# Top-2 experts of a hybrid image block: dense over all tokens, or on gathered token tiles

## What was changed

The gate phase no longer writes `cw`. It ranks each pair of token and chosen expert within its expert by matrix products with a triangle of ones, gives every expert a whole number of tiles of 128 pairs (79 tiles in all, the most that 9,216 pairs can need), and lists for each tile which rows to read (`from`), where to write (`to`) and which expert owns it (`own`): 72 steps of two one-hot matrices and one product. The tokens are transposed and stored as rows (`xt`). The expert phase takes tile by tile: an indirect DMA issued by GpSimd gathers 128 rows of 1 KB, they are transposed, go through one expert (whose weights TensorE addresses by a register loaded from `own`), and are scattered to `y2` by a second indirect DMA. In the products the tokens are now the stationary side, and the weights move: 512 columns up, 256 down. When all is scattered, a last loop reads both rows of every token, weighs and adds them, transposes them back and adds the residual, which has been loaded to `acc`. The expert loop is unrolled. The raw weight buffers are two instead of three, GpSimd sets 128 constants of `iota` instead of 8, and the biases are a product with a one-hot matrix.

```diff
+            for n in range(PAIRS_T):
                 sp.wait_ge(moved, n + 1)
-                sp.dma_start(P["cw"][:, n * 512:n * 512 + 512], cw_t[n % 2][:, :]).then_inc(stored[n % 2], 16)
+                sp.dma_start(P["xt"][1 + n * 256:1 + n * 256 + 256, :].rearrange("(a p) c -> p a c", p=128), xt[n % 2][:, :, :]).then_inc(stored[n % 2], 16)
...
+            pe.wait_ge(one_done, 3)
+            for c in range(2):
+                v = one[:, c, :, :].rearrange("p j e -> p (j e)")
+                pe.matmul(ps_c[:, c, 0:KB * E], keep["ones"][:, :], v, start=True, stop=True)
+                mm = pe.matmul(ps_r[:, c, 0:KB * E], tri[:, :], v, start=True, stop=True)
+            mm.then_inc(count_full, 1)
+            for n in range(JC):
+                pe.wait_ge(hot_done, 2 * n + 2)
+                mm = pe.matmul(ps_i[:, 0:TILES], hot_r[n % 2][:, :], hot_q[n % 2][:, :], start=n == 0, stop=n == JC - 1)
+                mm.then_inc(listed, 1)
...
+            act.wait_ge(rows_here, 64)
+            act.activation(we["rows"][:, :], rows[:, :], ACT.Copy).then_inc(rows_cut, 1)
+            for n in range(2 * E):
+                cut(n)
+            act.wait_ge(step_done, 3)
+            act.activation(dif[:, :, :], dif[:, :, :], ACT.Exp).then_inc(ex_done, 1)
+            act.activation(ex2[:, :, :], dif2[:, :, :], ACT.Exp).then_inc(ex_done, 1)
+            for n in range(PAIRS_T):
+                move(n)
...
+            dve.wait_ge(step_done, 5)
+            dve.wait_ge(const_done, 5)
+            eight = iota[:, 0:E].unsqueeze(1).to_broadcast([128, KB, E])
+            for c in range(2):
+                dve.tensor_tensor(one[:, c, :, :], eight, wide(pick[:, :, c:c + 1]), ALU.is_equal).then_inc(one_done, 1)
...
+            dve.wait_ge(count_full, 2)
+            for c in range(2):
+                last = dve.tensor_copy(tot[:, :, c, :], ps_c[:, c, 0:KB * E].rearrange("p (j e) -> p e j", e=E))
+            last.then_inc(rank_done, 1)
+            dve.wait_ge(rank_done, 1)
+            flat = lambda x: x[:, :, :, :].rearrange("p e c j -> p (e c j)")
+            dve.tensor_tensor_scan(flat(run), flat(mask), flat(tot), 0.0, ALU.mult, ALU.add).then_inc(rank_done, 1)
...
+            for n in range(JC):
+                if n >= 2:
+                    dve.wait_ge(listed, n - 1)
+                dve.tensor_scalar(hot_r[n % 2][:, :], iota[:, :], rt[:, n:n + 1], None, ALU.is_equal).then_inc(hot_done, 1)
+                dve.tensor_scalar(hot_q[n % 2][:, :], iota[:, 0:TILES], qt[:, n:n + 1], name[:, n:n + 1], ALU.is_equal, ALU.mult).then_inc(hot_done, 1)
...
+        ring = lambda name, n, shape, dt=F32: [s.sb(f"{name}{i}", shape, dt) for i in range(n)]
+        XR, YR = 3, 3
+        xg, yo = ring("xg", XR, [128, C]), ring("yo", YR, [128, C])
+        x_hi, x_lo = ring("x_hi", 2, [128, 2, 128], F32R), ring("x_lo", 2, [128, 2, 128], F32R)
+        sel = ring("sel", 3, [BROWS, 128], F32R)
+        g = ring("g", 2, [128, HF])
+        h_hi, h_lo = ring("h_hi", 2, [128, HB, 128], F32R), ring("h_lo", 2, [128, HB, 128], F32R)
+        yb = ring("yb", 2, [128, 2, TT // 128, C])
+        ps_x, ps_h, ps_t, ps_y = ([s.ps(f"{n}{i}", [128, 512]) for i in range(2)] for n in ("ps_x", "ps_h", "ps_t", "ps_y"))
...
+        @block.gpsimd
+        def _(pool):
+            def gather(i):
+                if i >= XR:
+                    pool.wait_ge(x_turned, i - XR + 1)
+                pool.indirect_dma_start(xg[i % XR][:, :], None, P["xt"], bass.IndirectOffsetOnAxis(we["from"][:, i:i + 1], 0)).then_inc(came[i % XR], 16)
+
+            def choose(i):
+                if i >= 3:
+                    pool.wait_ge(down_done, i - 2)
+                pool.tensor_copy(sel[i % 3][:, :], we["sel"][:, i:i + 1].to_broadcast([BROWS, 128])).then_inc(sel_done, 1)
+
+            def scatter(i):
+                pool.wait_ge(y_moved, i + 1)
+                pool.indirect_dma_start(P["y2"], bass.IndirectOffsetOnAxis(we["to"][:, i:i + 1], 0), yo[i % YR][:, :], None).then_inc(sent[i % YR], 16)
+
+            for i in range(2):
+                gather(i)
+            choose(0)
+            for i in range(TILES):
+                if i + 2 < TILES:
+                    gather(i + 2)
+                if i + 1 < TILES:
+                    choose(i + 1)
+                if i >= 2:
+                    scatter(i - 2)
+            scatter(TILES - 2)
+            scatter(TILES - 1)
...
+            for t in range(NTT):
+                sp.dma_start(acc[:, :, t * TT:t * TT + TT], P["x2"][t]).then_inc(acc_here, 16)
+            for k in range(YR):
+                sp.wait_ge(sent[k], 16 * ((TILES + YR - 1 - k) // YR))
+
+            def load(t):
+                if t >= 2:
+                    sp.wait_ge(both_done, BL * (t - 1))
+                for c in range(2):
+                    at = 1 + FAR * c + t * TT
+                    sp.dma_start(yb[t % 2][:, c, :, :], P["y2"][at:at + TT, :].rearrange("(a p) n -> p a n", p=128)).then_inc(y_here[t % 2], 16)
+
+            load(0)
+            for t in range(NTT):
+                if t + 1 < NTT:
+                    load(t + 1)
+                sp.wait_ge(out_done, t + 1)
+                b, n = divmod(t, TPI)
+                sp.dma_start(ov[b, :, :, n * TT:n * TT + TT], acc[:, :, t * TT:t * TT + TT]).then_inc(out_gone, 16)
+            sp.wait_ge(out_gone, 16 * NTT)
...
+            def turn_x(i):
+                pe.wait_ge(came[i % XR], 16 * (i // XR + 1))
+                if i >= 2:
+                    pe.wait_ge(xl_done, i - 1)
                 for h in range(2):
+                    mm = pe.transpose(ps_x[i % 2][:, h * 128:h * 128 + 128], xg[i % XR][:, h * 128:h * 128 + 128], keep["ident"][:, :])
+                mm.then_inc(x_turned, 1)
+
+            def up(i, e):
+                pe.wait_ge(sel_done, i + 1)
+                if i >= 2:
+                    pe.wait_ge(g_done, i - 1)
+                o = ps_h[i % 2][:, :]
+                pe.matmul(o, sel[i % 3][:, :], we["rows"][:, 0:HF], start=True, stop=False)
+                pe.wait_ge(xl_done, i + 1)
+                for h in range(2):
+                    w_hi = we["w1_hi"][:, bass.ds(e * (2 * HF) + h * HF, HF)]
+                    w_lo = we["w1_lo"][:, bass.ds(e * (2 * HF) + h * HF, HF)]
+                    pe.matmul(o, x_hi[i % 2][:, h, :], w_lo, start=False, stop=False)
+                    pe.matmul(o, x_lo[i % 2][:, h, :], w_hi, start=False, stop=False)
+                    mm = pe.matmul(o, x_hi[i % 2][:, h, :], w_hi, start=False, stop=h == 1)
+                mm.then_inc(up_done, 1)
+
+            def turn_h(i):
+                pe.wait_ge(g_done, i + 1)
+                if i >= 2:
+                    pe.wait_ge(hl_done, i - 1)
+                for b in range(HB):
+                    mm = pe.transpose(ps_t[i % 2][:, b * 128:b * 128 + 128], g[i % 2][:, b * 128:b * 128 + 128], keep["ident"][:, :])
+                mm.then_inc(h_turned, 1)
+
+            def down(i, e):
+                if i >= 2:
+                    pe.wait_ge(y_moved, i - 1)
+                o = ps_y[i % 2][:, 0:C]
+                pe.matmul(o, sel[i % 3][:, :], we["rows"][:, HF:HF + C], start=True, stop=False)
+                pe.wait_ge(hl_done, i + 1)
+                for b in range(HB):
+                    w_hi = we["w2_hi"][:, bass.ds(e * (HB * C) + b * C, C)]
+                    w_lo = we["w2_lo"][:, bass.ds(e * (HB * C) + b * C, C)]
+                    pe.matmul(o, h_hi[i % 2][:, b, :], w_lo, start=False, stop=False)
+                    pe.matmul(o, h_lo[i % 2][:, b, :], w_hi, start=False, stop=False)
+                    mm = pe.matmul(o, h_hi[i % 2][:, b, :], w_hi, start=False, stop=b == HB - 1)
+                mm.then_inc(down_done, 1)
+
+            turn_x(0)
+            before = None
+            for i in range(TILES):
+                e = pe.value_load(we["own"][0:1, i:i + 1], min_val=0, max_val=E - 1)
+                up(i, e)
+                if i + 1 < TILES:
+                    turn_x(i + 1)
+                if i:
+                    down(i - 1, before)
+                turn_h(i)
+                before = e
+            down(TILES - 1, before)
+            for t in range(NTT):
+                pe.wait_ge(both_done, BL * t + BL)
+                if t >= 2:
+                    pe.wait_ge(out_done, t - 1)
+                for h in range(2):
+                    o = (ps_x if h == 0 else ps_h)[t % 2]
+                    for a in range(BL):
+                        mm = pe.transpose(o[:, a * 128:a * 128 + 128], yb[t % 2][:, 0, a, h * 128:h * 128 + 128], keep["ident"][:, :])
+                mm.then_inc(back_done, 1)
...
+            def cut_x(i):
+                act.wait_ge(x_turned, i + 1)
+                if i >= 2:
+                    act.wait_ge(up_done, i - 1)
+                act.activation(x_hi[i % 2][:, :, :].rearrange("p a b -> p (a b)"), ps_x[i % 2][:, 0:C], ACT.Copy).then_inc(xh_done, 1)
+
+            cut_x(0)
+            for i in range(TILES):
```

(247 more changed lines are left out.)

155 lines of the change are left out of this document (70 added, 85 removed).

## The program it belongs to

```python
def _L1_ffn_ref(x, gate_w, gate_b, W1, b1, W2, b2):
    ...
    logits = xf @ gate_w + gate_b
    probs = jax.nn.softmax(logits, axis=-1)
    top2_vals, top2_idx = jax.lax.top_k(probs, 2)
    cw = jnp.zeros((N, Ee), dtype=xf.dtype).at[jnp.arange(N)[:, None], top2_idx].add(top2_vals)

    def step(acc, params):
        w1, bb1, w2, bb2, we = params
        h = jax.nn.gelu(xf @ w1 + bb1, approximate=False)
        y = h @ w2 + bb2
        return (acc + we[:, None] * y, None)
    out, _ = jax.lax.scan(step, jnp.zeros_like(xf), (W1, b1, W2, b2, cw.T))
...
t = t + _L1_attn_ref(_ln_t(t))
t = t + _L1_ffn_ref(_ln_t(t), L1_ffn_gate_w, L1_ffn_gate_b, L1_ffn_W1, L1_ffn_b1, L1_ffn_W2, L1_ffn_b2)
```

## The kernel as it stood

| what | us |
|---|---|
| time, median of 3 runs | 7052.55 (7045.46 to 7058.17) |
| the profiled execution: its own time | 7028.07 |
| the profiled execution: its span | 7026.3 |
| gate phase, from the first load of the gate's weights to the last transpose | 5933.9 to 6002.3 |
| expert phase, to the end of the span | from there to 7026.3 |
| TensorE busy, over the span | 5914.1 (84%) |

### Profiler output for the unedited kernel

The page is one execution under the profiler, slowest core; times in us unless marked ns, Lnnn a source line. Parts: engine busy times, 40 slices in busy tenths (PEclk is TensorE's granted clock), DMA queues, the critical chain, the costliest instruction groups (busy, mean ns, idle before and its releaser), DMA issues. The chain is left out here.

```text
span 7026.3 us, 91657 instructions
## 1 busy us (share of the span) xinstructions
PE 5914.1 (84%) x25080; PEld 4029.2 (57%) x25080; DVE 4434.9 (63%) x4277; ACT 4132.7 (59%) x8464; POOL 4339.4 (62%) x2753
## 2 busy tenths in 40 slices
PE   5666649999898999989899996557999996899999
PEld 2222225555555555555555553236999983688888
DVE  1555559999999999999999997733111124322222
ACT  2556558888787877878787884453222223343433
POOL 0333349999999999999999995401444441433333
PEclk6888869999999999999999998778999996899999
DMA  3443347777777777777777776620000002000000
GB/s 76 130 150 132 144 163 244 249 247 246 240 247 240 247 248 240 247 241 249 239 246 247 247 248 225 208 84 27 0 0 0 0 7 80 26 10 10 10 10 10
DMA packets 413334, 1038.98 MB, mean 148 GB/s; under 512 B 98712, under 2 KB 124944, under 8 KB 408280
## 3 DMA queue, kind: packets, MB, share of 16 engines
q1 hardware_dynamic: 409048, 1029.17, 45.1%
q10 hardware_dynamic: 3840, 4.72, 0.3%
HBM read 863.71 MB, written 170.02 MB: 147 GB/s over the span
## 5 line engine op out<-in xcount | busy, mean ns | idle before, releaser
L852 POOL TENSOR_TENSOR scan_hc<-scan_h,scan_c_rep 128x768 f32<-128x768 f32 x1536 | 2745.1, 1826 | 277.5 <-PE scan_ps_y L683 218.8
L683 PE MATMUL scan_ps_y<-scan_hc,keep_ident 128*128 128x512 f32 (+1 forms) x6144 | 2221.4, 489 | 21.6 <-ACT scan_y L718 21.6
L817 DVE TENSOR_TENSOR_SCAN scan_h<-scan_da,scan_h,scan_ps_p 128x768 f32<-128x768 f32 x896 | 1573.2, 1794 | 0.0
L683 PEld LDWEIGHTS scan_ps_y<-scan_hc,keep_ident 128*128 128x128 f32 x6144 | 1069.7, 191 | 824.2 <-issue 740.0
L774 ACT ACTIVATE scan_da<-scan_dd,layer_a_neg 128x768 f32<-128x768 f32 x1344 | 1209.0, 925 | 194.5 <-DVE scan_h L817 190.3
L735 ACT ACTIVATE scan_warm<-scan_du_t 128x128 f32<-128x128 f32 x4032 | 1242.8, 388 | 2.3 <-PE scan_ps_p L674 1.8
L1194 POOL TENSOR_TENSOR attn_e_lo<-attn_e,attn_e_hi 128x384 fp32r<-128x384 f32 x432 | 438.3, 1015 | 762.6 <-DVE attn_e_hi L1185 762.6
L1568 POOL TENSOR_TENSOR moe_h_lo<-moe_hg,moe_h_hi 128x384 fp32r<-128x384 f32 x384 | 393.9, 1027 | 634.5 <-ACT moe_h_hi L1544 634.5
L817 DVE TENSOR_TENSOR_SCAN scan_h<-scan_da,scan_ps_p 128x768 f32<-128x768 f32 x448 | 760.6, 1733 | 2.0 <-ACT scan_da L774 2.0
L796 DVE TENSOR_TENSOR scan_ps_p<-scan_ps_p,scan_dd 128x768 f32<-128x768 f32 x672 | 634.4, 944 | 133.0 <-PE scan_ps_p L666 132.7
L1584 DVE TENSOR_TENSOR moe_hg<-moe_hg,moe_ps_w 128x384 f32<-128x384 f32 x384 | 212.8, 554 | 702.0 <-ACT moe_hg L1550 537.0
(11 more groups left out here) (220 smaller groups left out, 9601.9 us busy)
## 6 DMA issues: line engine op xcount, KB each, us to landing
scan_c_rep<-bc_dram SPq DMA_DIRECT2D x1536, 384.0 KB, 4.2
dd_dram<-delta_dd SPq DMA_DIRECT2D x96, 768.0 KB, 3.4
scan_dd<-dd_dram SPq DMA_DIRECT2D x96, 768.0 KB, 5.6
scan_b_rep<-bc_dram SPq DMA_DIRECT2D x192, 384.0 KB, 4.8
y_dram<-scan_y SPq DMA_DIRECT2D x96, 384.0 KB, 4.5
merge_y<-y_dram SPq DMA_DIRECT2D x32, 1152.0 KB, 10.6
delta_pad<-xn_dram SPq DMA_DIRECT2D x16, 576.0 KB, 29.1
xs_dram<-delta_xs SPq DMA_DIRECT2D x8, 1152.0 KB, 26.4
```

Of the source, the lines that this page charges most:

```text
L683: mm = pe.matmul(ps_y[:, lo:hi], keep["ident"][:, :], hc[t % HR][:, lo:hi], start=n == 0, stop=n == N - 1)
L817: dve.tensor_tensor_scan(view(h[n]), view(x), view(y), start, ALU.mult, ALU.add).then_inc(scan_done, 1)
L852: pool.tensor_tensor(hc[t % HR][:, :], h[t % N][:, :], c_rep[t % CR][:, :], ALU.mult).then_inc(hc_done, 1)
```

## Forecast, written ahead of the run

TensorE was taken to bound the expert phase. Replacing 1,024 + 68 us (experts, gate) by 185 + 418 + 66 (gate, experts, last loop) saves 423 us, giving 6,630 us, range 6,500 to 6,800.

## On the chip

Faster: a run takes 6.7% less time than it did.

The median falls from 7049.01 to 6575.95 us, 473 us less; the ratio is 0.9332, 95% interval 0.9310 to 0.9354.

| part | before, us | after, us |
|---|---|---|
| all ahead of the gate's first load | 5933.9 | 5947.8 |
| gate phase, to the experts' first operation on TensorE | 75 | 157 |
| experts, to the start of the last scatter (before: to the end) | 1017 | 371 |
| last loop | none | 101 |

The account below looks back on a forecast made before the run.

Parts of the forecast that it names:

- The main cause: Expert phase: 1,024 us for eight experts on every token, TensorE-bound; the change keeps about a quarter of those products.
- The forecast's rival: Expert phase: chain not overlapped or GpSimd held, 11 us a tile, 870 us for 79, time about 7,090; slower given 0.05.
- Products of a tile: Expert tile on TensorE: 7 products of 512 columns, 1.6 us, and 13 of 256, 1.6 us; with transposes 4.1 us.
- six transposes: Expert tile on TensorE: six transposes at 0.144 us each, 0.9 us a tile.
- 1.1 us more a tile: Expert tile: allowance for two unpriced indirect transfers on GpSimd and TensorE's register load and addresses, raising 4.1 to 5.2 us.
- 5.2 us a tile: Expert phase: estimated time of each tile, 411 us for 79 tiles, plus 7 us to fill.
- The gate phase, 185 us: Gate phase grows to 185 us instead of 68: splits 60, moves 35, VectorE operations 35, one-hot steps 50.
- The order: Gate phase: 16 weight splits, then ScalarE's token moves, then counting behind the moves, then 72 one-hot steps.
- The moves: Gate phase: ScalarE moves the transposed tokens only after the 16 weight splits, about 35 us.
- the counting: Gate phase: waits behind the moves, then some dozen VectorE operations, about 35 us.
- the 2.6 us of the row: Gate phase: profile-row time pricing the counting's VectorE operations, taken as up to 2.6 us and more each.
- The last loop, 14 MB at 213 GB/s: Loop after the final scatter: moves 14 MB at 213 GB/s, 66 us, in the open.

## Review

### Why the prediction was right, and which of its steps missed

The main cause is as forecast: the experts' work on TensorE shrinks to the chosen tokens. The part fell from 1017 to 371 us. Before, in a window of 500 us, TensorE ran 2,398 products and was busy 96% of the time; after, it is busy 360 of 360 us, 4.62 us for each of 79 tiles of 128 pairs of token and expert. That this work sets the tile is shown by that and by leaving out, of the three products of high and low parts that make one, the two with low parts: it took 101 of 360 us out of the tiles. Plain transfers in place of the indirect ones left the time at 6577.3 us against 6575.9. The forecast's rival, a tile of 11 us in a chain that isn't overlapped or behind a GpSimd held by indirect transfers, did not come: GpSimd was busy 49 of 100 us.

The total of 6,630 us (range 6,500 to 6,800) was 54 us above the measured 6,576. Its terms missed on both sides: the gate phase came out 35 us shorter than forecast, the experts 40 us shorter, the last loop 35 us longer. That the first and the last cancel is luck.

- *Products of a tile, scaled from products of 384 columns, and six transposes, to 4.1 us.* This step failed. It priced the two bias products by columns alone, and they have 40 rows among products of 128. With the same products padded to 128 rows a tile took 3.82 us, with 40 rows 4.62 us: 0.80 us a tile, 62 us, were missing from the sum. The transposes were priced too high, which hid some of it: at 0.9 us a tile, where the padded kernel's starts leave them 0.5.
- *1.1 us more a tile for indirect transfers and register addresses, an estimate.* Also wrong, the other way. With the expert of each tile, and so the addresses, known beforehand a tile took 0.02 us less, with plain transfers no less. So 5.2 us a tile was forecast and 4.62 measured, 46 us less over 79 tiles.
- *The gate phase, 185 us, with 7 us to fill the experts.* It took 157 us with the fill. The order was right: weights split (to 6009 us), tokens moved (to 6035), pairs counted (6037 to 6047), 72 one-hot steps (about 48 us). The moves were forecast at 35 us and took 26, the counting at 35 and took 10: by the traces, the 2.6 us of the row it was priced by is not that operation's own price (see the last section).
- *The last loop, 14 MB at 213 GB/s, 66 us.* It took 101 us. A rate seen elsewhere was used without asking whether loads overlap; here each load waits behind a store that waits for the work on the load before it. With the stores issued by another engine the loop took 68 us at 250 to 267 GB/s, and the kernel's time fell to 6548.2 us.

Of the 646 us that the experts gave up, the gate and the last loop took back 82 + 101.

### What to carry to other kernels

Price a skipped computation by its stage, and add the stages that sorting and joining bring: here more than a quarter of the gain (183 of 646 us) went there. Work on a saturated TensorE is not only columns; look at the distances between starts and at the idle time of the weight loads, since the busy share stayed at 100% while products of 40 rows cost their neighbours. Before a transfer rate seen elsewhere is used for a loop, ask whether its loads are issued before the work on the last one ends: here the loop moved 145 GB/s without that, and 250 to 267 with it.

### What the runs showed of the hardware

Two products of 40 rows among products of 128 rows cost 0.80 us a tile beyond what the same products padded to 128 rows cost, with no instruction added or taken away. The traces show where: with 40 rows the weight loads of the products behind them start with these products (6301.53 and 6301.54; 6303.66 and 6303.66), padded they start 0.23 and 0.12 us ahead, and the idle time ahead of the loads in question fell from 61.8 to 6.7 us. The Trainium skill's page "TensorEngine Tiling (Array Packing)", section "Tiling Modes", says that a change of the tiling mode drains TensorE. The 0.80 us agree in direction; that the 40 rows are such a change is not shown by a run.

Some of VectorE's operations stretch while GpSimd works. The same comparison, 128 x 288, in the kernel before and after:

```profile
5982.71 2.60 DVE L1434 TENSOR_TENSOR gate_cw<-gate_iota,gate_pick 128x288 f32<-128x288 f32 x1
```

```profile
5993.43 0.83 DVE L1497 TENSOR_TENSOR gate_one<-gate_iota,gate_pick 128x288 f32<-128x288 f32 x2
```

Before, GpSimd was splitting weights without a pause, 2.4 us each; after, the two comparisons (0.83 us together) fell into a gap between two splits. Not every operation stretches: the 36 row maxima of the gate took 2.54 us in both kernels, before with GpSimd idle, after with a split running beside most of them. This is read from the traces and was not varied by a run.
